# Four layers of attention and MLP on 8 cores: the first head pair's queries and keys written three-fold by TensorE, the rest in four chunks, and five score banks in the last stages

**Profiler page.** One profiled execution on the slowest core, in us unless ns is written; L12 is line 12 of the kernel. 1 busy time (PEld: TensorE's weight loads), 2 busy tenths in 40 slices (PEclk: granted clock), 3 DMA queues, 4 the chain that ended last, 5 costly groups with the idle time before them and its releaser, 6 DMA issues.

```text
span 1049.6 us, 14798 instructions; the slowest of 8 cores (1025.5 to 1049.6 us)
## 1 busy us (share of the span) xinstructions
PE 913.7 (87%) x5883; PEld 570.7 (54%) x5883; DVE 654.9 (62%) x1075; ACT 492.2 (47%) x894; POOL 207.1 (20%) x210
## 2 busy tenths in 40 slices
PE   2846999999878998899999979999889899948877
PEld 1633333333266885433333337988777778835346
DVE  6433899998076574799999518365444655727713
ACT  2202368877724322348777763351125144213733
POOL 2125700000002030670000000000479000306600
PEclk9866999999998998999999998888769999978958
DMA  6265200000060014620000015300623300143100
GB/s 179 77 151 133 69 2 1 3 1 2 1 180 0 1 50 122 163 71 2 2 2 2 2 42 130 30 1 1 134 82 97 93 30 1 57 116 97 37 1 12
DMA packets 21968, 57.14 MB, mean 54 GB/s; under 512 B 4854, under 2 KB 10116, under 8 KB 21899
## 3 DMA queue, kind: packets, MB, share of 16 engines
q1 hardware_dynamic: 16747, 40.76, 15.7%
q0 software_dynamic: 5152, 15.44, 5.4%
HBM read 32.96 MB, written 0.34 MB: 32 GB/s over the span
## 4 chain that ended last, share of the span: by engine, by line
PE 68%; DVE 13%; DMA 7%; SPq 6%; ACT 3%; issue 2%; DVEq 0%; ACTq 0%
PE ps L1339 17%; PE ps L1582 13%; PE ps L1567 11%; PE ps L1537 8%; DVE maxima L1183 5%; SPq L607 3%; PE ps L1675 3%; PE ps L1677 3%; PE ps L1676 3%; DMA q_stack<-neg_parts 2%; PE ps L1325 2%; DMA k_stack<-low 2%; SPq L620 2%; PE ps L1453 2%; ACT prob L936 1%
## 5 line engine op out<-in xcount | busy, mean ns | idle before, releaser
L1183 DVE TENSOR_REDUCE maxima<-ps 128x2 f32<-128x1024 f32 x288 | 341.0, 1221 | 96.4 <-PE ps L1537 92.9
L936 ACT ACTIVATE prob<-ps 128x512 f32<-128x512 f32 x576 | 303.1, 601 | 155.1 <-PE ps L1567 152.8
L1582 PE MATMUL ps<-prob,V 128*32 128x512 f32 (+1 forms) x1280 | 179.1, 577 | 0.4 <-ACT o_T L925 0.3
L1567 PE MATMUL ps<-q_stack,k_stack 56*128 56x512 f32 x512 | 151.4, 474 | 20.9 <-DMA q_stack<-neg_parts 10.4
L1567 PEld LDWEIGHTS ps<-q_stack,k_stack 56*128 56x128 f32 x512 | 66.3, 185 | 152.2 <-ACT prob L936 111.4
L1537 PE MATMUL ps<-k_stack,q_stack 54*128 54x512 f32 x608 | 118.8, 448 | 22.7 <-DMA k_stack<-low 17.2
L1537 PEld LDWEIGHTS ps<-k_stack,q_stack 54*128 54x128 f32 x608 | 57.8, 191 | 65.3 <-DVE maxima L1183 29.6
L955 ACT ACTIVATE hid<-ps 128x512 f32<-128x512 f32 (+1 forms) x63 | 35.7, 567 | 94.5 <-PE ps L1339 85.2
L1675 PE MATMUL ps<-w_hi,hid_hi 128*128 128x288 f32 x234 | 73.0, 312 | 0.0
L1676 PE MATMUL ps<-w_hi,hid_lo 128*128 128x288 f32 x234 | 70.6, 302 | 0.0
L1677 PE MATMUL ps<-w_lo,hid_hi 128*128 128x288 f32 x234 | 70.6, 302 | 0.0
(11 more groups left out here) (168 smaller groups left out, 1459.5 us busy)
## 6 DMA issues: line engine op xcount, KB each, us to landing
ada_tile<-ada_w SPq DMA_DIRECT2D x3, 1944.0 KB
raw<-w_fc POOLq DMA_DIRECT2D x12, 432.0 KB, 4.4
raw<-w_fc POOLq DMA_DIRECT2D x12, 384.0 KB, 4.7
raw<-w_qkv SPq DMA_DIRECT2D x8, 432.0 KB, 9.8
q_stack<-high SPq DMA_DIRECT2D x24, 144.0 KB
k_stack<-high SPq DMA_DIRECT2D x24, 144.0 KB
mods<-mods_scratch SPq DMA_DIRECT2D x3, 864.0 KB, 4.5
raw<-w_fc_x POOLq DMA_DIRECT2D x8, 220.5 KB, 4.4
```

The costliest lines, as they stand in the source:

```text
L936: nc.scalar.activation(prob[:, turn % 2, k], ps[:, u % 3], ACT.Exp, scale=ATTN_SCALE).then_inc(exp_done, 1)
L1183: nc.vector.reduce_max(dst, ps[:, bank:bank + 2], AX_X).then_inc(aux_free, 1)
L1567: ins = nc.tensor.matmul(ps[:, u % 3, j * width:(j + 1) * width], k_of(head, SROWS, slice(kc * P, (kc + 1) * P)), q_of(l, head, SROWS, col ...
L1582: ins = nc.tensor.matmul(ps[TILE_HEADS * j:TILE_HEADS * (j + 1), 7, 0:width], V[:, kc, head * VW:head * VW + TILE_HEADS], prob[:, turn % 2 ...
```

**Timings so far.**

- time, median of 3 runs: 1051.16 us (1046.46 to 1054.33)
- the profiled execution: 1051.43 us, span of its slowest core 1049.6 us
- spans of the cores: 1025.5 to 1049.6 us
- TensorE busy: 913.7 us (87%)
- VectorE busy: 654.9 us (62%)
- ScalarE busy: 492.2 us (47%)
- GpSimd busy: 207.1 us (20%)
- chain that ended last: PE 68%, DVE 13%, DMA 7%, SPq 6%, ACT 3%
- 50 to 75 us (layer 0, chunks to maxima): TensorE busy 12.67 us, granted clock 0.59
- 75 to 100 us (layer 0, maxima to first turns): TensorE busy 13.72 us, granted clock 0.68
- 150 to 200 us (layer 0, steady turns): TensorE busy 49.52 us, VectorE 46.66 us, clock 1.00
- 900 to 950 us (layer 3, chunks to maxima): TensorE busy 33.60 us, granted clock 0.83

**Reference program.**

```python
ada = jax.nn.silu(c) @ W_ada + b_ada
shift_msa, scale_msa, gate_msa, shift_mlp, scale_mlp, gate_mlp = jnp.split(ada, 6, axis=-1)
h = _modulate(_layernorm(x), shift_msa, scale_msa)
# _attention(h): qkv = h @ W_qkv + b_qkv, 16 heads of 18
scores = jnp.einsum('blhd,bmhd->bhlm', q * scale, k)
attn = jax.nn.softmax(scores, axis=-1)
o = jnp.einsum('bhlm,bmhd->blhd', attn, v).reshape(b, l, c)
x = x + gate_msa * (o @ W_proj + b_proj)
h = _modulate(_layernorm(x), shift_mlp, scale_mlp)
x = x + gate_mlp * (jax.nn.gelu(h @ W_fc1 + b_fc1) @ W_fc2 + b_fc2)
```

**Modification.** The queries and keys of heads 0 and 1 no longer pass through a chunk. ScalarE copies their weight columns three times side by side (`repeat_weights`, into `wt_hi`, `wt_lo`, `wt_x`), so that one product (`pair`) puts all three terms' rows of both heads into one bank of PSUM in stack order. ScalarE rounds the bank into the stack (`pair_high`), and VectorE subtracts in place where the low part belongs (`pair_low`). The other 14 heads make four chunks of 126 rows. Chunk products, pair products, the first maxima and the value tiles are put in a new order on TensorE, with banks 0 to 3 for chunks and values and 4 to 7 for the first maxima. One chunk (two in the last layer) is loaded ahead of the first negated maxima. In the last stage of each layer the scores go round five banks instead of three.

```diff
-NM = 5
+NM = 4
 M_HEADS = 7
-M_ROWS = [126, 126, 126, 126, 72]
+M_ROWS = [126] * NM
+PAIR_COLUMN = sum(M_ROWS)
...
     if l == LAST:
-        q, k = [(0, h) for h in range(NH)], [(1, h) for h in range(NH)]
-        n = 2 * M_HEADS
-        return q[:n] + k[:n] + q[n:] + k[n:]
-    return [(w, h + j) for h in range(0, NH, 2) for w in range(2) for j in range(2)]
+        return [(w, h) for w in range(2) for h in range(2, NH)]
+    return [(w, h + j) for h in range(2, NH, 2) for w in range(2) for j in range(2)]
...
-HIGH_ROWS, LOW_ROWS = ((0, HD), (0, 2 * HD)), ((2 * HD,), (HD,))
-FIRST_LOADS = [3] * LAST + [4]
+HIGH_ROWS, LOW_ROWS = ((0, HD), (HD, 2 * HD)), ((2 * HD,), (0,))
+FIRST_LOADS = [[0]] * LAST + [[0, 2]]
+LATER_LOADS = [[[1], [2], [3]]] * LAST + [[[1, 3]]]
+PAIR_LOW = (32, 0)
...
 def value_bank(t):
-    return (0, 1, 2, 7)[t % 4]
-def qk_pair(e):
-    return (3, 0, 1, 2, 3)[e]
+    return t % 4
+def aux_bank(l, n):
+    if n < len(PLANS[l][0]):
+        return 4 if n % 2 else 6
+    return 5 if n % 2 == 0 or n > AUX[l].index(("split", len(PASSES[l]) - 1)) else 3
+def score_bank(l, u):
+    last = COUNTS["unit"][l] - TT * PASS_UNITS[l][-1]
+    return u % 3 if u < last else (u - last) % 5
+def bank_user(l, u):
+    same = [v for v in range(max(0, u - 5), u) if score_bank(l, v) == score_bank(l, u)]
+    return same[-1] if same else None
...
-    homes = (p_region, p_region + 8 * T, wp_region + 20 * D, wp_region + 56 * D, h_region)
+    homes = (p_region, h_region, wp_region + 20 * D, wp_region + 56 * D)
     high = [place(f"high{i}", [P, T], F32R, where) for i, where in enumerate(homes)]
     low = [place(f"low{i}", [P, T], F32R, where + 4 * T) for i, where in enumerate(homes)]
+    wt_region = spare + 12 * TILE_HEADS + 4 * ADA_N
+    wt_hi = place("wt_hi", [P, 2, 4 * LOW], F32R, wt_region)
+    wt_lo = place("wt_lo", [P, 2, 4 * LOW], F32R, wt_region + 32 * LOW)
+    wt_x = place("wt_x", [P, 4 * LOW], F32R, wt_region + 64 * LOW)
...
         def q_of(l, head, n, cols):
             return (q_last if l == LAST else q_stack)[lane_rows(head, n), head // 2, cols]
+        def three_times(src):
+            cols = src[:, PAIR_COLUMN:PAIR_COLUMN + 4 * HD].rearrange("p (h d) -> p h d", h=4)
+            return cols.unsqueeze(2).broadcast_to([src.shape[0], 4, 3, HD])
...
+        def pair_banks(l):
+            out = [(1, 0, 6), (0, 0, 7), (1, 1, 4)] + [(0, 1, 3)] * (l < LAST)
+            return [(what, n, bank, HALF if what else min(HALF, columns_of(l, 0))) for what, n, bank in out]
+        def pair_stack(l, what):
+            return k_stack if what else q_last if l == LAST else q_stack
...
-                for j in range(2):
-                    sp.dma_start(k_stack[lane_rows(j, 2, TERMS)].bitcast(F32).rearrange("r h (a t) -> r (h a) t", t=P),
-                                 ones2[0:2].bitcast(F32).unsqueeze(1).broadcast_to([2, PAIRS * TT, P])).then_inc(rows_loaded, 16)
...
-                for e in range(FIRST_LOADS[l]):
+                sp.wait_ge(pair_high_done, before("pairs", l) + 3)
+                for j in range(2):
+                    sp.dma_start(k_stack[lane_rows(j, 2, TERMS)].bitcast(F32).rearrange("r h (a t) -> r (h a) t", t=P),
+                                 ones2[0:2].bitcast(F32).unsqueeze(1).broadcast_to([2, PAIRS * TT, P])).then_inc(rows_loaded, 16)
+                for e in FIRST_LOADS[l]:
...
-                    if FIRST_LOADS[l] + p < NM:
-                        load_chunk(FIRST_LOADS[l] + p)
+                    if p < len(LATER_LOADS[l]):
+                        for e in LATER_LOADS[l][p]:
+                            load_chunk(e)
...
+            def repeat_weights(l):
+                if l == CROSS:
+                    return
+                act.wait_ge(wq_chain, 7 * l + 7)
+                for dst, src in ((wt_hi, wq_hi), (wt_lo, wq_lo)):
+                    for i in range(2):
+                        nc.scalar.copy(by_terms(dst[:, i]), three_times(src[:, i])).then_inc(wt_ready, 1)
+                    nc.scalar.copy(fill(dst[:]), fill_of(src[:])).then_inc(wt_ready, 1)
+                nc.scalar.copy(by_terms(wt_x[0:XROWS]), three_times(wq_x[0:XROWS])).then_inc(wt_ready, 1)
+                nc.scalar.copy(fill(wt_x[0:XROWS].unsqueeze(1)), fill_of(wq_x[0:XROWS].unsqueeze(1))).then_inc(wt_ready, 1)
...
+                def pair_high(i):
+                    what, n, bank, cols = pair_banks(l)[i]
+                    act.wait_ge(pair_ready, before("pairs", l) + i + 1)
+                    nc.scalar.copy(pair_stack(l, what)[0:LOW + TERMS, 0, n * HALF:n * HALF + cols], ps[0:LOW + TERMS, bank, 0:cols]).then_inc(pair_high_done, 1)
...
+                def queries_and_keys():
                     if l == 0:
                         act.wait_ge(rows_stored, 16)
-                    for e in range(NM):
-                        rows, cols, bank = M_ROWS[e], chunk_columns(l, e), 2 * qk_pair(e)
-                        act.wait_ge(qk_ready, before("parts", l) + e + 1)
-                        src = ps[0:rows, bank:bank + 2].rearrange("p n t -> p (n t)")[:, 0:cols]
-                        nc.scalar.copy(high[e][0:rows, 0:cols], src).then_inc(high_parts_done, 1)
+                    if l == LAST:
+                        chunk_high(0)
+                        chunk_high(1)
+                    pair_high(1)
+                    pair_high(2)
+                    if l < LAST:
+                        chunk_high(0)
+                        pair_high(3)
+                        chunk_high(1)
+                    chunk_high(2)
+                    chunk_high(3)
...
-                for e in range(NM if l != CROSS else 0):
-                    rows, cols, bank = M_ROWS[e], chunk_columns(l, e), 2 * qk_pair(e)
+                def pair_low(i):
+                    what, h, bank, cols = pair_banks(l)[i]
+                    dve.wait_ge(pair_high_done, before("pairs", l) + i + 1)
+                    for lane in range(0, P, LOW):
+                        rows = slice(lane + PAIR_LOW[what], lane + PAIR_LOW[what] + HD)
+                        terms = pair_stack(l, what)[rows, 0, h * HALF:h * HALF + cols]
+                        ins = nc.vector.tensor_tensor(terms, ps[rows, bank, 0:cols], terms.bitcast(F32), ALU.subtract)
+                    ins.then_inc(pair_low_done, 1)
...
+                if l != CROSS:
+                    pair_low(0)
+                    if l == LAST:
+                        chunk_low(0)
+                        chunk_low(1)
+                    pair_low(1)
+                    pair_low(2)
                 aux = before("aux", l)
                 if l != CROSS:
                     for n, item in enumerate(AUX[l]):
-                        bank = 3 + 2 * (n % 2)
+                        if l < LAST:
+                            if n == 2:
+                                pair_low(3)
+                            if n in (1, 4, 5, 7):
+                                chunk_low((1, 4, 5, 7).index(n))
+                        elif n in (1, 3):
+                            chunk_low(2 + n // 2)
+                        bank = aux_bank(l, n)
                         dve.wait_ge(aux_ready, aux + n + 1)
                         if item[0] == "max":
...
+                def pair(i):
+                    what, n, bank, cols = pair_banks(l)[i]
+                    moving = acts(slice(n * HALF, n * HALF + cols))
+                    stationary = weights(wt_hi, wt_lo, wt_x, slice(2 * LOW * what, 2 * LOW * what + LOW + TERMS))
+                    product(ps[0:LOW + TERMS, bank, 0:cols], stationary, moving).then_inc(pair_ready, 1)
...
-                    rows, cols = M_ROWS[e], chunk_columns(l, e)
-                    if e == NM - 1 and n == 0:
-                        pe.wait_ge(low_parts_done, before("parts", l) + 1)
-                    c, r0 = min(cols, HALF), M_HEADS * HD * e
-                    ins = product(ps[0:rows, 2 * qk_pair(e) + n, 0:c], weights(wq_hi, wq_lo, wq_x, slice(r0, r0 + rows)),
-                                  acts(slice(n * HALF, n * HALF + c)))
-                    if (n + 1) * HALF >= cols:
+                    cols = min(HALF, chunk_columns(l, e))
+                    r0 = M_HEADS * HD * e
+                    if e >= 2 and n == 0:
+                        pe.wait_ge(low_parts_done, before("parts", l) + e - 1)
+                    bank = 2 * (e % 2) + n
+                    ins = product(ps[0:M_ROWS[e], bank, 0:cols], weights(wq_hi, wq_lo, wq_x, slice(r0, r0 + M_ROWS[e])),
+                                  acts(slice(n * HALF, n * HALF + cols)))
+                    if (n + 1) * HALF >= chunk_columns(l, e):
                         ins.then_inc(qk_ready, 1)
...
+                def pair_done(n):
+                    pe.wait_ge(pair_low_done, before("pairs", l) + n)
                 def queries_and_keys():
-                    wide = [chunk_columns(l, e) > HALF for e in range(NM)]
                     split_done(0, 0)
-                    for e in range(3):
```

(156 more changed lines are left out.)

17 lines of the change are left out of this document (7 added, 10 removed).

**Predicted.** The prediction took TensorE's waits for DMA transfers into the stacks and for negated maxima as the bound: 40 + 9 - 9 - 6 - 4 = 30 us saved, giving 1021 us, range 1005 to 1041 us.

**After the run.** Change in run time: -2.8%.

The changed kernel takes 1020.61 us (median of 4 runs, 1014.26 to 1027.04), the kernel before 1050.08 us beside it: the ratio is 0.9718, with a 95% interval of 0.9644 to 0.9792. The predicted time was 1021 us. Some executions of every kernel here, before and after, run some per cent longer on one die; the ratios leave them out.

A forecast was written before the change was run, and what follows sets the result against it.

The forecast's parts named there:

- 6 us of overlap: First head pair: VectorE's eight maxima, 1.22 us each, run under chunk and value products; gain 3 us a layer, 9 us.
- 7.6 us of products: TensorE: two more 512-column products in layers 0 and 1, half a one in the last; cost about 9 us in all.
- 4.4 us of VectorE: Pair subtractions, three or four of two pieces a layer: 13 us in all, up to half exposed, cost 6 us.
- 2.7 us of ScalarE: Copies that repeat the weights on ScalarE: 1 to 2 us a layer, cost 4 us in all.
- all five chunks carried by DMA before the first maximum can start: Before the change, all five chunks are rounded, subtracted and carried by DMA before each self-attention layer's first row maximum.
- I take away 31.5 and 8.5 us: TensorE's waits for low parts in three layers and for layer 0's negated maxima behind queued loads go: 40 us.
- The five score banks touch only the stage without maxima; I give them nothing.: Score banks of each layer's last stage, five instead of three: no gain counted.
- The rival, that VectorE holds up the banks and the gain turns into waits for VectorE: VectorE's alternating work holds up banks, weight copies delay the first chunk's split: 1056 us; slower by over 1% given 0.04.

**Why the prediction was right in its sum and wrong in its layers.**

The forecast was 1021 us, and 1020.61 us were measured. The number is right because misses nearly cancelled. By the forecast's own terms layers 0 and 1 were to gain 17 us (17.2 and 8.5 us of waits and 6 us of overlap, less 7.6 us of products, 4.4 us of VectorE and 2.7 us of ScalarE); to their last scores they gained 35.5 us (24.2 and 11.3, median of the cores of the profiled executions). Layer 3 was to gain 13 us by the same terms and lost 11.2 us. That makes 24.3 us, and some 5 us of the gain are placed by no trace.

**The main cause, as predicted.** In layers 0 and 1 the first row maxima waited for rounded and subtracted queries and keys to be carried into the stacks by DMA. With the first pair written in place they come 22.6 us earlier in layer 0 (38.2 to 15.6 us after the first chunk product, median of the cores) and 10.6 us earlier in layer 1. Two halves of the change, the pair in place and the loads held back, are both needed for that to reach the end. When the first maxima were made to wait for the first chunk's transfer again, after all chunk products and with the loads still held back, the kernel took 1050.7 us; with the same order and without the wait it took 1027.4 us. (These 23.3 us may be more than the old wait cost, as the first maximum of layer 1 then came at 35.2 us and not at the 25.8 us of the kernel before.) When three chunks instead of one were loaded ahead of the negated maxima, the maxima were early all the same and the kernel took 1059.7 us. And the kernel before, with two chunks ahead in place of three, which takes a third of the queue away, did not become faster (0.996, 0.990 to 1.002). Before the change SyncE had issued the queued loads at 74.2 us and the negated maxima were ready at 79.8 us (layer 0, core 2, from the program's start): the two were nearly in step, and taking away either alone uncovers the other: with three chunks ahead the first scores of layer 0 came at 64.7 us, before the change at 63.3 us, with both halves at 45.4 us (us after the first chunk product).

**A reading that was wrong.** The prediction has all five chunks carried by DMA before the first maximum can start. The first maximum waits for one chunk's transfer in layers 0 and 1 and for two chunks' in layer 3; in layer 0, on core 2, it started 63.3 us from the program's start, while SyncE issued the loads of two further chunks until 74.2 us. The waits that were added up are real all the same.

**The size of the queue's share was wrong.** I gave the loads ahead of the negated maxima 8.5 us, the wait seen in layer 0 before. That was the slowest core's. In the same execution core 0 waited 7.8 us for it and the six others between nothing and 3.2 us, so it was no measure of all cores; and it showed only what was left of the queue after the maxima's own delay had hidden most of it. Once the maxima were early, three chunks ahead cost 19.3 us in layer 0 and 17.2 us in layer 1 at the first scores (median of the cores). The Trainium skill, "DMA: Bandwidth & Descriptors", Issuing engines are not separate DMA queues, says that the sequencer's time to start a DMA is usually small beside the DMA. For a single one the trace agrees, 0.77 us of issuing for most of them (up to 2.5 us for some) against 3.8 us and more until the last one has landed. Issued one behind another they are not small: 36 issues took 33.5 us of SyncE.

**The step that failed: "I take away 31.5 and 8.5 us", of which the 31.5 us stand for three layers.** The forecast struck out all waiting for the chunks' low parts. 14.3 us of the 31.5 us belonged to layer 3, and there nothing went: TensorE now waits 24.1 us for them. A stage of the last layer has four heads, so its first maxima need two chunks beside the pair: the wait is still 11.1 us. And the change held two further chunks back until after the negated maxima, where the third stage's maxima then waited another 13.0 us for them. With all four chunks of layer 3 loaded ahead of the negated maxima, as four of the five were before the change, the kernel took 1006.1 us, and layer 3 came to its last scores 99.2 us after its first chunk product, against 114.3 us in the changed kernel and 103.1 us before. I had seen that two chunks, not one, stand ahead in the last layer, and did not ask which heads its first stage has, nor when the two that were held back are needed.

**The second miss: "The five score banks touch only the stage without maxima; I give them nothing."** With three banks ScalarE stood idle for 0.54 us in each turn of 2.6 us of the last stage; with five it runs its exponentials back to back, 20 in 9.90 us. Back on three banks, layers 0 and 1 took 4.2 and 5.2 us longer to their last scores, 9.4 us in all, and the kernel's ratio to the kernel before rose from 0.972 to 0.984 (intervals 0.964 to 0.979 and 0.977 to 0.990, so the 9.4 us rest on the traces).

**The smaller terms.** Overlap of the maxima with the products was put at 3 us a layer; moving them behind the products cost 2.7 us in each of layers 0 and 1. The pieces of the pair's subtraction were put at half of 1.22 us and took 0.68 to 0.69 us for 512 columns. The copies that repeat the weights were put at 1 to 2 us a layer, an estimate without a measurement under it; they take 2.6 us of ScalarE a layer (0.37 us for each of five, 0.22 to 0.26 us for each of three); no wait of TensorE in the trace is for them. The rival, that VectorE holds up the banks and the gain turns into waits for VectorE, showed itself only as 2.2 us of waiting for chunks' low parts and 1.5 us for the pair's.

**The clock** was no term of the sum. The granted clock in layer 0, between 50 and 75 us, rose from 0.56 to 0.66 (by core) to 1.00 on all cores. It fell back to 0.66 to 0.80 when the wait for the transfer was put back, and with three chunks ahead it was 0.50 from 78 to 93 us, while TensorE stood almost idle (0.29 us of work). It follows the wait, so it is part of what the removed wait was worth, and its own share was not measured. Of the 18.5 us that layers 0 and 1 gained beyond the forecast, 9.4 us are the banks'; how the rest divides between the queue and the clock stays open. To the first scores the two layers gained 22.6 us (17.9 and 4.7), and the other 12.9 us behind them.

**The spread of the cores** explains the profiled pair and not the gain. In the profiled executions the slowest core fell by 32.8 us, the median core by 23.1 us. In the one before, cores 2 and 3 needed 285.3 and 283.4 us from the last scores of layer 1 to the first chunk product of layer 3, the six others 273.8 to 277.5 us, and the mean clock of core 3 was 0.81 from 650 to 750 us, where core 0 had 0.95; the cause of it stays open. Over more executions the two fall alike: the median core from 1041.4 to 1012.3 us, the slowest from 1048.9 to 1018.8 us (thirteen executions before, four after).

**What to carry to other kernels.**

Before a wait is struck from the sum, look for what comes ready just after it: the row of the wait behind it, here 8.5 us, is only what the first wait leaves uncovered, and the length of the queue (issues times the duration of one) is the safer bound: 33.5 us for three chunks, against 19.3 us lost. A saving read in one stage holds for another only if that stage has the same parts; ask of every stage which heads, tiles or chunks it needs first, and of every transfer that is put off, when its first reader comes. And where an engine stands idle for the same short time in every turn, count the buffers between it and its producer: two more banks gave 9.4 us here, with no instruction taken away.

**What the runs showed of the hardware.**

- One DMA issue on SyncE took 0.77 us for most pieces of a chunk (one or two heads' 18 rows, 72 or 144 KB), and up to 2.5 us for the first ones of layer 0. Twelve of them made one chunk's transfer, so 9 us or more pass in issuing alone before the last landing of 3.8 to 12.6 us is counted.
- A small transfer behind a full queue is late by the queue: the negated maxima (2 or 4 KB a piece) landed 12.05 us after the start of the last issue behind three chunks, and 2.60 to 2.96 us after it with no load just before them, in layers 0 and 1 of the changed kernel.
- A subtraction of VectorE on 18 partitions and 512 columns took 0.68 to 0.69 us, and one on 126 partitions and 1024 columns 1.22 us: twice the columns took 1.8 times as long, at seven times the partitions.
